# A graph layer on one core: ranks by one matmul, and the halves of the lanes' sums added on GpSimd

**Profile.** One profiled execution on the slowest core, in us unless ns is written; L12 is line 12 of the kernel. 1 busy time (PEld: TensorE's weight loads), 2 busy tenths in 40 slices (PEclk: granted clock), 3 DMA queues, 4 the chain that ended last, 5 costly groups with the idle time before them and its releaser, 6 DMA issues.

```text
span 1481.7 us, 43765 instructions
## 1 busy us (share of the span) xinstructions
PE 1364.6 (92%) x13327; PEld 1163.2 (79%) x13327; DVE 1257.3 (85%) x2326; ACT 1255.7 (85%) x2562; POOL 1247.6 (84%) x1229
## 2 busy tenths in 40 slices
PE   5999999999999999999999999999999999999997
PEld 3787778878778887778887788787878877788776
DVE  6898888988888888888888889888888889898874
ACT  4888888889889888888888888888888888888886
POOL 2888889888888888988888888888988889888896
PEclk9999999999999999999999999999999999999998
DMA  1000000000000000000000000000000000000000
GB/s 33 6 12 17 15 15 13 11 12 16 15 15 8 15 12 15 15 16 8 12 16 15 15 8 15 12 15 15 15 8 12 15 15 15 9 15 11 9 5 6
DMA packets 52778, 19.46 MB, mean 13 GB/s; under 512 B 36099, under 2 KB 52612, under 8 KB 52612
## 3 DMA queue, kind: packets, MB, share of 16 engines
q1 hardware_dynamic: 52612, 16.94, 4.5%
HBM read 12.73 MB, written 4.19 MB: 11 GB/s over the span
## 4 chain that ended last, share of the span: by engine, by line
PE 37%; ACT 27%; issue 17%; POOL 9%; DVE 8%; ACTq 1%; DVEq 0%; SPq 0%; POOLq 0%; DMA 0%
PE D L944 20%; ACT D L425 9%; ACT relu L432 9%; POOL total L345 4%; PE pa L904 3%; PE D L954 3%; ACT slot L405 3%; DVE run L692 3%; POOL half L347 3%; DVE pick L682 2%; PE pa L920 2%; DVE pick L670 2%; DVE relu L709 1%; PE pv L930 1%; PE pv L929 1%
## 5 line engine op out<-in xcount | busy, mean ns | idle before, releaser
L944 PE MATMUL D<-uv,pick 128*128 128x192 f16 x8192 | 824.8, 247 | 54.7 <-ACT D L425 34.3
L944 PEld LDWEIGHTS D<-uv,pick 128*128 128x128 bf16 x8192 | 682.8, 98 | 165.8 <-issue 58.3
L425 ACT ACTIVATE D<-minus_u 128x768 f32<-128x768 f32 x640 | 520.0, 813 | 100.3 <-DVE relu L709 73.0
L692 DVE SCALAR_TENSOR_TENSOR run<-D,run 128x768 f32<-128x768 f32 x512 | 486.0, 949 | 44.7 <-PE D L944 41.0
L432 ACT ACTIVATE relu<-D 128x768 f32<-128x768 f32 x384 | 308.8, 804 | 89.6 <-PE D L944 77.2
L345 POOL TENSOR_TENSOR total<-total,relu 128x384 f32<-128x384 f32 x256 | 295.7, 1175 | 86.8 <-ACT relu L432 78.7
L339 POOL TENSOR_TENSOR total<-relu 128x384 f32<-128x384 f32 x256 | 269.9, 1075 | 60.2 <-DVE relu L709 51.7
L675 DVE TENSOR_SCALAR pick<-slot 128x2048 bf16<-128x2048 bf16 x256 | 242.9, 950 | 0.0
L692 DVE SCALAR_TENSOR_TENSOR run<-D,empty 128x768 f32<-128x768 f32 x128 | 122.1, 954 | 88.7 <-ACT empty L456 35.4
L347 POOL TENSOR_TENSOR half<-total 128x384 f32<-128x384 f32 x128 | 170.3, 1331 | 10.1
L358 POOL TENSOR_TENSOR half<-half,run 128x384 f32<-128x384 f32 x128 | 154.5, 1207 | 2.3 <-issue 2.3
(11 more groups left out here) (149 smaller groups left out, 1777.2 us busy)
## 6 DMA issues: line engine op xcount, KB each, us to landing
adj_in<-in_adj_dram SPq DMA_DIRECT2D x32, 256.0 KB, 2.7
x_in<-in_x_dram SPq DMA_DIRECT2D x32, 128.0 KB, 2.2
out_dram<-y SPq DMA_DIRECT2D x128, 32.0 KB, 1.5
w1a<-in_L_gnn_W_dram SPq DMA_DIRECT2D x1, 48.0 KB
w1b<-in_L_gnn_W_dram SPq DMA_DIRECT2D x1, 48.0 KB
w_top<-in_L_gnn_W_dram SPq DMA_DIRECT2D x1, 24.0 KB
w_low<-in_L_gnn_W_dram SPq DMA_DIRECT2D x1, 24.0 KB
w_uv<-in_L_gnn_b_dram SPq DMA_DIRECT2D x1, 0.8 KB
```

The lines of the kernel that those rows point to most:

```text
L425: nc.scalar.activation(D[buffer(c)][:, :, 0:H], minus_u[q][:].unsqueeze(1).to_broadcast([P, CS, H]), ACT.Copy, scale=-1.0).then_inc(u_set, 1)
L692: return nc.vector.scalar_tensor_tensor(out=run[q][:], in0=D[buffer(c)][:, :, 0:H], scalar=0.0, in1=with_, op0=ALU.max, op1=op)
L944: last = pe.matmul(d[:, PER_BANK * k + s, 0:H], one_hot, uv[q][:, t, H:2 * H], start=False, stop=not alone and s == PER_BANK - 1 and t == ...
```

**Starting point.**

| | us |
|---|---|
| time, median of 3 (lowest to highest) | 1482.34 (1480.93 to 1483.84) |
| the profiled execution's own time | 1483.45 |
| its span in the trace | 1481.7 |
| TensorE busy (matmuls) | 1364.6 (92%) |
| VectorE busy | 1257.3 (85%) |
| ScalarE busy | 1255.7 (85%) |
| GpSimd busy | 1247.6 (84%) |

**Reference program.**

```python
# x: [128 graphs, 128 nodes, 64], adj: [128, 128, 128], about a quarter of it nonzero, W1: [128, 192], W2: [192, 64]
mask = (adj > 0.0).astype(x.dtype)
W1a, W1b = (W1[:F], W1[F:])
xj_proj = x @ W1a
diff = x[:, :, None, :] - x[:, None, :, :]
h = jax.nn.relu(xj_proj[:, :, None, :] + diff @ W1b + b1)
hm = jnp.einsum('bjkh,bjk->bjh', h, mask)
deg = jnp.sum(mask, axis=-1)
x = _layernorm(x + hm @ W2 + deg[..., None] * b2, axis=-1)
```

**Patch.** The identity with 256 and the triangle become one matrix, `rank_b` = triangle + 255 on the diagonal (which the triangle has as 1), so each of the two rankings takes one matmul less for each four graphs. The lanes' table loses the matmul with the identity and the two that gave degree/4 less 8; VectorE reads `lanes_b` and `degree` in their place, in the same number of instructions. For each graph GpSimd adds the two halves of the lanes' sum, `half_l`, once more into `sum_l`, and TensorE brings one tile back in place of two. One `pick` matrix is made in graph 3 in place of graph 2 of each four, and ScalarE copies the mask of the lanes ahead of setting chunk 8, not behind it.

```diff
--- before.py
+++ after.py
@@ -54,13 +54,13 @@
     NA = len(BY_ACT)
     ND = len(BY_DVE)
     PICK_ORDER = (0, 1, 2, 3, 6, -6, -3, 4, 5, 8)
-    PICK_AT = ((1, 5), (1, 7), (1, 8), (2, 1), (2, 3), (2, 5), (2, 7), (3, 1), (3, 3), (3, 7))
+    PICK_AT = ((1, 5), (1, 7), (1, 8), (2, 1), (2, 3), (2, 7), (3, 1), (3, 3), (3, 5), (3, 7))
     PICKS = len(PICK_ORDER)
     OC = (N - BASE) // CS
     FAR = -64.0
-    AWAY = 256.0
-    ADDS = 9
-    CONSTS = 17 + OC
+    AWAY = 255.0
+    ADDS = 10
+    CONSTS = 16 + OC
     TOP = 2.0 ** -13
     EPS = 1e-5
     EXPONENT = 0x7F800000
@@ -79,12 +79,10 @@
         below = sb("below", [P, P], F32)
         ident_b = sb("ident_b", [P, P], BF16)
         minus_b = sb("minus_b", [P, P], BF16)
-        away_b = sb("away_b", [P, P], BF16)
+        rank_b = sb("rank_b", [P, P], BF16)
         ones_b = sb("ones_b", [P, P], BF16)
         lane_b = sb("lane_b", [P, N], BF16)
         node = sb("node", [P, 1], F32)
-        quarter_b = sb("quarter_b", [P, P], BF16)
-        chunks_b = sb("chunks_b", [1, G], BF16)
         lane_slots = sb("lane_slots", [1, G, N], BF16)
         below_b = sb("below_b", [P, P], BF16)
         zero_b = sb("zero_b", [P, PER_BANK * H], BF16)
@@ -138,7 +136,8 @@
         run = [sb(f"run{q}", [P, CS, H], F32) for q in range(2)]
         total = sb("total", [P, CS, H], F32)
         half = sb("half", [P, 2, H], F32)
-        half_l = [sb(f"half_l{q}", [P, 2, H], F32) for q in range(2)]
+        half_l = sb("half_l", [P, 2, H], F32)
+        sum_l = [sb(f"sum_l{q}", [P, H], F32) for q in range(2)]
         acc = [sb(f"acc{p}", [P, G, H + 1], F32) for p in range(2)]
         h_t = sb("h_t", [HH + 1, 2 * N], F32)
         z = [sb(f"z{q}", [P, F], F32) for q in range(2)]
@@ -309,10 +308,9 @@
                 nc.gpsimd.memset(x_in[p][:, :, F:F + 1], 1.0).then_inc(pool_const, 1)
             nc.gpsimd.memset(ones_b[:], 1.0).then_inc(pool_const, 1)
             nc.gpsimd.memset(w2_mean[:], 0.0).then_inc(pool_const, 1)
-            nc.gpsimd.memset(chunks_b[:], -float(BASE // CS)).then_inc(pool_const, 1)
             for m in range(OC):
                 nc.gpsimd.memset(limits[:, :, m], float(BASE + m * CS)).then_inc(pool_const, 1)
-            pool.wait_ge(pool_const, 11 + OC)
+            pool.wait_ge(pool_const, 10 + OC)
             nc.gpsimd.affine_select(out=ident[:], in_=ident[:], compare_op=ALU.not_equal, fill=1.0, base=0,
                                     pattern=[[-1, P]], channel_multiplier=1).then_inc(pool_const, 1)
             nc.gpsimd.affine_select(out=below[:], in_=below[:], compare_op=ALU.is_ge, fill=0.0, base=0,
@@ -348,17 +346,19 @@
 
             def add_lanes(b, q):
                 pool.wait_ge(relu_done, NA * b + 3)
+                nc.gpsimd.tensor_tensor(half_l[:], relu[:, 2, 0:2], relu[:, 2, 2:4], ALU.add).then_inc(added, 1)
+                pool.wait_ge(added, ADDS * b + 6)
                 wait(pool, h_t_ready, b - 1)
-                nc.gpsimd.tensor_tensor(half_l[q][:], relu[:, 2, 0:2], relu[:, 2, 2:4], ALU.add).then_inc(added, 1)
+                nc.gpsimd.tensor_tensor(sum_l[q][:], half_l[:, 0], half_l[:, 1], ALU.add).then_inc(added, 1)
 
             def add_run(b, q, p, gi):
                 pool.wait_ge(sum_done, ND * (b + 1))
                 pool.wait_ge(o_acc, OC * (b + 1) + 1)
                 pool.wait_ge(added, ADDS * b + 5)
                 nc.gpsimd.tensor_tensor(half[:], half[:], run[q][:, 0:2], ALU.add).then_inc(added, 1)
-                pool.wait_ge(added, ADDS * b + 7)
+                pool.wait_ge(added, ADDS * b + 8)
                 nc.gpsimd.tensor_tensor(half[:], half[:], run[q][:, 2:4], ALU.add).then_inc(added, 1)
-                pool.wait_ge(added, ADDS * b + 8)
+                pool.wait_ge(added, ADDS * b + 9)
                 nc.gpsimd.tensor_tensor(acc[p][:, gi, 0:H], half[:, 0], half[:, 1], ALU.add).then_inc(added, 1)
 
             scale_degrees(0, 0)
@@ -480,7 +480,7 @@
 
             nc.scalar.preload_act_table(ACT.Sqrt)
             act.wait_ge(pool_const, CONSTS)
-            act.wait_ge(const, 12)
+            act.wait_ge(const, 11)
             copy_mask_t(0)
             number_slots(0, 0)
             for s in range(1, CS):
@@ -525,13 +525,13 @@
                     take_relu(b, 5)
                     if more:
                         low_part(b + 1, 1 - q)
+                    if later and gi == 3:
+                        copy_mask_l(n + 1)
                     set_u(b, q, 8)
                     if later and gi == 0:
                         copy_mask_t(n + 1)
                     if later and gi == 2:
                         copy_lane_t(n + 1, 1 - p)
-                    if later and gi == 3:
-                        copy_mask_l(n + 1)
                     if known_above(b, 1):
                         deviation(b - 2, q)
                     if more:
@@ -565,16 +565,16 @@
             nc.vector.tensor_copy(ident_b[:], ident[:]).then_inc(const, 1)
             nc.vector.tensor_copy(below_b[:], below[:]).then_inc(const, 1)
             nc.vector.tensor_scalar(minus_b[:], ident[:], -1.0, None, ALU.mult).then_inc(const, 1)
-            nc.vector.tensor_scalar(away_b[:], ident[:], AWAY, None, ALU.mult).then_inc(const, 1)
+            nc.vector.scalar_tensor_tensor(out=rank_b[:], in0=ident[:], scalar=AWAY, in1=below[:], op0=ALU.mult,
+                                           op1=ALU.add).then_inc(const, 1)
             dve.wait_ge(s_w, 96)
             nc.vector.tensor_tensor(w_uv[0:F, 0:H], w1a[:], w1b[:], ALU.add).then_inc(const, 1)
             nc.vector.tensor_scalar(w_uv[0:F, H:2 * H], w1b[:], -1.0, None, ALU.mult).then_inc(const, 1)
             nc.vector.tensor_scalar(w2_top[:], w2_top[:], 0.5, None, ALU.mult).then_inc(const, 1)
             nc.vector.tensor_scalar(w2_low[:], w2_low[:], 0.5, None, ALU.mult).then_inc(const, 1)
-            nc.vector.tensor_scalar(quarter_b[:], ident[:], 1.0 / CS, None, ALU.mult).then_inc(const, 1)
             nc.vector.tensor_scalar(centre[0:F], ident[0:F, 0:F], 0.5, -0.5 / F, ALU.mult, ALU.add).then_inc(const, 1)
             nc.vector.memset(centre[F:F + 1], 0.0).then_inc(const, 1)
-            dve.wait_ge(const, 12)
+            dve.wait_ge(const, 11)
 
             nc.vector.tensor_reduce(pad[0:F + 1, 0:1], w_uv[:], AX.X, ALU.max,
                                     apply_absolute_value=True).then_inc(w_max_s, 1)
@@ -612,7 +612,7 @@
 
             def copy_scale(n, p):
                 wait(dve, degree_done, n - 1)
-                nc.vector.tensor_copy(scale[p][:], pv[:, 5 * G:7 * G]).then_inc(scale_done, 1)
+                nc.vector.tensor_copy(scale[p][:], pv[:, 3 * G:5 * G]).then_inc(scale_done, 1)
 
             def make_mask(n, p):
 
@@ -638,19 +638,21 @@
 
                 dve.wait_ge(place_ready, n + 1)
                 wait(dve, beyond_done, n)
-                nc.vector.tensor_scalar(full[:], pv[:, 2 * G:3 * G], float(P), float(OC), ALU.is_gt,
+                nc.vector.tensor_scalar(full[:], pv[:, G:2 * G], float(P), float(N // CS), ALU.is_gt,
                                         ALU.mult).then_inc(placed, 1)
                 wait(dve, o_step, G * (OC + 1) * (n - 1))
-                nc.vector.tensor_reduce(lanes_i[p][:], pv[0:1, 2 * G:3 * G].unsqueeze(2), AX.X,
+                nc.vector.tensor_reduce(lanes_i[p][:], pv[0:1, G:2 * G].unsqueeze(2), AX.X,
                                         ALU.max).then_inc(placed, 1)
                 wait(dve, rank_l_ready, n)
-                nc.vector.tensor_scalar(first_b[:], pv[:, 4 * G:5 * G], float(CS), None, ALU.mult).then_inc(placed, 1)
+                nc.vector.tensor_scalar(first_b[:], pv[:, 2 * G:3 * G], float(CS), None, ALU.mult).then_inc(placed, 1)
                 dve.wait_ge(placed, 6 * n + 1)
                 nc.vector.scalar_tensor_tensor(out=last[:], in0=full[:], scalar=FAR, in1=pv[:, 0:G], op0=ALU.mult,
                                                op1=ALU.add).then_inc(placed, 1)
-                nc.vector.tensor_tensor(slots_f[:], pv[:, G:2 * G], full[:], ALU.max).then_inc(placed, 1)
+                nc.vector.scalar_tensor_tensor(out=slots_f[:], in0=lanes_b[:], scalar=float(BASE // CS), in1=full[:],
+                                               op0=ALU.add, op1=ALU.max).then_inc(placed, 1)
                 dve.wait_ge(placed, 6 * n + 5)
-                nc.vector.tensor_tensor(fewer[p][:], pv[:, 3 * G:4 * G], slots_f[:], ALU.subtract).then_inc(placed, 1)
+                nc.vector.scalar_tensor_tensor(out=fewer[p][:], in0=degree[p][:], scalar=1.0 / CS, in1=slots_f[:],
+                                               op0=ALU.mult, op1=ALU.subtract).then_inc(placed, 1)
 
             def compare_lanes(n):
 
@@ -835,8 +837,7 @@
 
             def count_neighbours(n):
                 pe.wait_ge(mask_t_done, n + 1)
-                pe.matmul(pv[:, 0:G * N], below_b[:], mask_t[:], start=True, stop=False)
```

(23 more changed lines are left out.)

**Effect.** The kernel now needs 0.81% less time.

| | us |
|---|---|
| the changed kernel, median of 4 (lowest to highest) | 1470.63 (1468.97 to 1471.65) |
| the kernel before beside it, median of 4 | 1482.15 |
| ratio, 95% interval | 0.9919 (0.9907 to 0.9931) |
| the changed kernel's profiled execution, its own time and its span | 1470.5, 1468.7 |

A forecast was written before the change was run, and what follows sets the result against it. No engine was taken to bound all of the loop; the fullest differs by graph, TensorE having the largest sum. Gains of 1.15 us for four graphs, 32 times, give 37 us: 1482 less 37 is 1445 us, between 1418 and 1480.

The forecast's parts named there:

- TensorE has the largest sum, and part of its 115 us comes back: Four-graph groups: TensorE sums to 42.82 of 46 us, loses 115 us in all (3.6 a group), not all coming back.
- each graph gains by what its fullest engine loses: Four-graph groups: second gains 0.15 us (ScalarE), third about 0.4 (VectorE), fourth and first 0.3 each; 1.15 us together.
- The step on GpSimd's backlog: GpSimd gains 0.75 us a graph, 96 us in all; backlog of third and fourth graphs worked off in the next first.
- The prediction's rival: GpSimd's backlog holds ScalarE's and VectorE's results in third and fourth graphs: 0.7 us more 32 times, 1505 us; slower: 0.11.

The follow-up runs named there:

- the kernel before with short code: The kernel before, with all but one of the matmuls taken out of a branch that is never entered: 1476.6 us, ratio 0.9962.
- the one with long code: The changed kernel with six more matmuls written into a branch that is never entered: 1505.5 us, ratio 1.0151.

**Why the prediction had the direction and missed the size.**

The changed kernel takes 0.9919 of the time before (0.9907 to 0.9931), 11.5 us less; 37 less were forecast.

**The main cause of the 11.5 us is GpSimd's new addition, not TensorE's lost work.** Taken apart by runs, as shares of the time before (one per cent is 14.8 us): keeping the kernel before and only shortening code that is never executed gave -0.38%; adding the ranks by one matmul, the shorter table and the new order of calls +0.19%; adding GpSimd's addition of 128x192 while TensorE still gave both tiles back -1.19%; and giving one tile back, with the changed kernel's own length of code, +0.57%. The sum is -0.81%. GpSimd's extra 0.7 us a graph made the kernel about 17 us faster while TensorE gave both tiles back; with one tile given back it was worth 3.7 us, 10.6 in the loop, of which 6.9 were lost outside it. What it does is seen where it shifts GpSimd's later additions against VectorE's comparisons: in the fourth graph of each four one comparison of 128x2048 then takes 0.68 us and not 1.31, a subtraction of the same size 1.40 and not 1.78, and that graph takes 10.95 us and not 11.95. The third graph pays for it with 10.57 and not 9.98 us, and VectorE's busy time rose by 18 us in all, so the two engines did not hold each other up less in sum, but in places that matter less. A delay made of four additions of 128x4 shortened the fourth graph to 11.02 us just the same and gave the third 10.62, but lengthened the second from 11.52 to 13.10, so that kernel took 1491.7 us. So the shift is shown as the cause in the fourth graph; that it accounts for the whole 17 us is likely, and not shown.

That the time fell, as forecast, is luck: of the two parts that made it fall the addition stood in the forecast as a burden, and the shorter code not at all.

**The step "TensorE has the largest sum, and part of its 115 us comes back" failed.** Already the 115 us were too many: the busy time of the groups that shrank or went fell by about 97 us, as the lanes' matmuls overlap (147.6 to 91.3 us), and TensorE's own by 46 (1364.6 to 1318.8). And TensorE, busy 42.8 of 46 us for four graphs, did not pace them: its matmuls wait for ScalarE to set a buffer, ScalarE for VectorE to have read it. In the changed kernel's page 73.4 us of the idle time before its commonest matmul are put down to ScalarE, and of ScalarE's before setting a buffer 109.7 to VectorE:

```profile
L940 PE MATMUL D<-uv,pick 128*128 128x192 f16 x8192 | 837.0, 247 | 95.1 <-ACT D L425 73.4
L425 ACT ACTIVATE D<-minus_u 128x768 f32<-128x768 f32 x640 | 520.8, 814 | 127.3 <-DVE relu L711 109.7
```

Beside the addition, halving the lanes' matmuls was worth nothing in the loop: 88.72 us for eight graphs against 88.63 with both tiles. Without the addition it was worth 0.69 us (89.47 against 90.16), some 10 us in 14 passes, where 74 us of matmuls went. The smaller ranks and table, 41 us of matmuls, together with the new order, left the kernel 3.5 us slower than the kernel before with short code.

**The step "each graph gains by what its fullest engine loses" failed too.** For the four graphs -0.3, -0.15, -0.4 and -0.3 us were forecast. In the group without the jump +0.54, +0.08, +0.16 and -0.56 were measured, in the group with it -0.08, +0.10, +0.16 and -2.07. Beside the kernel before with short code, which has no stall at the jump either, it is -0.41, +0.08, +0.17 and -0.57 in the first group and +0.01, +0.03, +0.16 and -0.61 in the second: only the fourth graph gains in both. The comparison that left the third graph did not shorten it beside the addition: a kernel with the ranks, the table and the order but no addition had 9.98 us there, before it was 10.40, with the addition 10.57. And what the third graph gained without the addition, 0.42 us as forecast, the fourth lost (11.27 to 11.63): the comparison's arrival there had no price in the forecast. And an engine that is busy 11.35 of 11.56 us did not pace its graph: with ScalarE busy 9.65 us in the second graph, by shorter copies, that graph took 11.70 and the kernel 1475.7 us; with 1.9 us of VectorE's work taken out of every four graphs the kernel took 1478.1. Neither is less than 1470.6.

**Missing from the prediction: the code that TensorE fetches.** Before the change the instruction queue moved 142 packets, 2.33 MB, and TensorE stood still 1.1 to 1.9 us at each jump back; the change took 84 of TensorE's instructions (42 matmuls and their weight loads) out of the body of eight graphs, and 24 packets are left. With as much code put back into a branch that is never entered, the changed kernel executes the same and takes 1505.5 us: 142 packets, 2.9 to 3.4 us idle at each jump, and a granted clock of 1.2 GHz behind it for part of the next graph. So not fetching is worth 35 us to the changed kernel (45 in the loop, less what the changed kernel loses ahead of the loop and on leaving it), while the kernel before lost only 5.8 us by not fitting, since it made up most of the stall in the next graph (10.86 us against 11.79 with short code). The Trainium skill (Runtime: NRT & Kernel Launch, "Instruction fetch mechanics") says that a taken branch whose target isn't in the current window of two pages, of 256 instructions each, forces a fetch before execution can go on. In the kernel before and in the one with long code the trace agrees, with 118 packets of 16.4 KB for 13 jumps, which is nine for each. In the changed kernel it does not: the jump goes back over some 790 matmuls and as many weight loads, more than two such pages, and fetches nothing. There the measurement decides.

**Not in the prediction either: the ends.** The 14 passes gained 21.0 us and the rest gave 8.0 back. The first graph after the loop went from 13.7 to 18.5 us, with TensorE idle 2.77 us and then at 1.2 GHz; in kernels with the addition and shorter or longer code it takes 13.4. Why only this length of code pays there stays open. Nor was it settled why the stall at the jump is 3.02 us in one kernel and 1.52 in the other.

**The step on GpSimd's backlog held as a sum, with nothing to spare.** It was forecast that GpSimd could take 0.75 us more a graph and work off its backlog. The instruction takes 0.71 us, and the kernel did not become slower, though its third graph did (9.98 to 10.57 us). But with the same addition made twice the kernel took 1554.0 us: 83 us more for 90 us of work. The prediction's rival, 1505 us if GpSimd's backlog holds up the others, may have been one such instruction away. Whether a full GpSimd or new meetings with VectorE cost the 83 us is open: its second graph took 13.1 us with GpSimd busy 12.28, and the kernel with four additions of 128x4 took as long there with GpSimd busy 10.80.

That GpSimd and VectorE hold each other up is seen in pairs of instructions: the one that starts second is stretched, whichever it is. A comparison of 128x2048 took 0.68 us when it began 0.17 us ahead of GpSimd's addition, which then took 0.96 and not 0.59; it took 1.31 us when it began 0.24 us behind one. The Trainium skill (SBUF — State Buffer, "Who interferes with whom") says that the two share a port pair as an exclusive lock, and that the order of issue decides who blocks. These pairs agree.

**What to carry to other kernels.**

Where four engines are each busy 84% or more and hand buffers round, busy time of the fullest engine is not a price: here 74 us of matmuls were worth nothing beside the addition and some 10 us without it, and 90 us more on the engine beside VectorE made one kernel 17 us faster. Before such a sum, look at which instructions of VectorE and GpSimd have more than one duration in the trace, since a shift will re-deal those. And when a change alters the number of instructions in a hardware loop, look at the packets of the instruction queue and at idle time with no releaser at the jump back, and test with code in a branch that is never entered.

**What the runs showed of the hardware that was not expected.**

Code that is never executed moved the time by 35 us (1470.6 to 1505.5) in one kernel and by 5.8 us (1482.4 to 1476.6) in the other. Idle stretches of about 3 us of TensorE were followed by a granted clock of 0.50, so that eight matmuls took 1.49 us where they take 0.82; those of 1.1 to 1.9 us at the jumps of the kernel before were not. But in the kernel with the addition twice, waits of 1.41 and 0.74 us with 0.83 us of matmuls between them were followed by 0.50 as well, so a single idle stretch does not tell it. An instruction of 128x4 on VectorE, which took 0.22 us in one kernel, took 0.91 us in another where GpSimd's additions of 128x384 ran beside it, so the smallest instruction can pay for the other's length.
